# A long convolution whose products become the stationary operand, with repeated x brought by ScalarE's queue

**Trace summary.** How to read it: one execution, slowest core, us unless ns; L and a number is a source line. 1 busy time by engine, 2 the same in 40 slices (tenths; PEclk the granted TensorE clock), 3 DMA queues, 4 the chain that set the end, 5 groups by cost and what they waited for, 6 DMA issues and landing times. The chain is left out here.

```text
span 2229.7 us, 27676 instructions
## 1 busy us (share of the span) xinstructions
PE 1922.6 (86%) x9393; PEld 1403.5 (63%) x9394; DVE 1275.3 (57%) x1784; ACT 757.0 (34%) x1302; POOL 466.6 (21%) x388
## 2 busy tenths in 40 slices
PE   2788888888599999999977777774599999999996
PEld 2333333333478888888855555553489998789875
DVE  4777787775423323233359999997444444444442
ACT  2366666668311212121142112112233333333331
POOL 3212122200000000000037667650202202220211
PEclk7799999999789999999989999997699999999998
DMA  6333333330110101000022324315224424442431
GB/s 186 65 68 63 63 63 66 60 61 2 57 57 0 57 0 56 0 0 0 0 68 68 81 81 87 76 35 208 78 98 127 115 71 128 128 135 77 128 92 19
DMA packets 65640, 157.54 MB, mean 71 GB/s; under 512 B 13961, under 2 KB 20329, under 8 KB 65545
## 3 DMA queue, kind: packets, MB, share of 16 engines
q1 hardware_dynamic: 55000, 135.05, 22.0%
q0 software_dynamic: 8960, 18.89, 4.5%
q10 hardware_dynamic: 1584, 2.36, 0.5%
HBM read 113.51 MB, written 19.14 MB: 59 GB/s over the span
## 5 line engine op out<-in xcount | busy, mean ns | idle before, releaser
L445 DVE TENSOR_REDUCE a_maxima<-a_ring 128x2 f32<-128x1024 f32 x256 | 300.4, 1219 | 22.6 <-PE a_ring L587 22.5
L360 ACT ACTIVATE a_weights<-a_score_ps 128x512 f32<-128x512 f32 x468 | 254.1, 595 | 162.2 <-PE a_score_ps L615 153.2
L1339 PE MATMUL c_y<-c_kv_hi,c_toeplitz 128*128 128x512 f32 x576 | 213.2, 454 | 72.0 <-DVE c_kv_lo L1226 71.2
L957 DVE TENSOR_TENSOR f_inter<-f_silu,f_gu_ps 128x512 f32<-128x512 f32 x64 | 44.0, 688 | 321.5 <-ACT f_silu L876 321.5
L1824 DVE TENSOR_TENSOR e_inter<-e_silu,e_unit 128x320 f32<-128x320 f32 (+1 forms) x88 | 50.9, 579 | 269.3 <-PE e_unit L1894 249.0
L1339 PEld LDWEIGHTS c_y<-c_kv_hi,c_toeplitz 128*128 128x128 f32 x576 | 117.5, 209 | 124.6 <-issue 88.6
L1745 POOL DMA_INDIRECT out<-e_y,r_add_rows x40 | 64.8, 1619 | 508.7 <-DVE e_y L1841 499.9
L1894 PE MATMUL e_unit<-e_x_hi,e_gu_hi 128*128 (+1 forms) x704 | 159.8, 349 | 11.9 <-issue 11.9
L876 ACT ACTIVATE f_silu<-f_gu_ps 128x512 f32<-128x512 f32 x64 | 38.3, 598 | 379.8 <-PE f_gu_ps L999 379.8
L1187 POOL TENSOR_TENSOR c_kv<-c_v_back,c_x_rows 128x512 f32<-128x512 f32 x128 | 146.8, 1158 | 86.6 <-PE c_y L1342 86.4
L1894 PE MATMUL e_unit<-e_x_hi,e_gu_lo 128*128 (+1 forms) x704 | 159.6, 349 | 0.0
(11 more groups left out here) (253 smaller groups left out, 3599.8 us busy)
## 6 DMA issues: line engine op xcount, KB each, us to landing
r_raw<-in_experts SPq DMA_DIRECT2D x64, 768.0 KB, 4.3
c_toeplitz<-k_split SPq DMA_DIRECT2D x32, 512.0 KB, 5.0
f_raw<-in_ffn SPq DMA_DIRECT2D x16, 768.0 KB, 6.8
c_x_rows<-in_ctx_rows SPq DMA_DIRECT2D x32, 256.0 KB, 2.6
a_ctx_raw<-in_ctx SPq DMA_DIRECT2D x8, 512.0 KB, 3.8
a_stack0q<-a_qk_hi SPq DMA_DIRECT2D x64, 64.0 KB, 2.3
a_stack1k<-a_qk_hi SPq DMA_DIRECT2D x64, 64.0 KB, 2.3
a_stack1q<-a_qk_hi SPq DMA_DIRECT2D x64, 64.0 KB, 2.3
```

Of the source, the lines that this page charges most:

```text
L360: act.activation(weights[:, step % 2, 2 * u + half, :], score_ps[:, (2 * pair + half) % BANKS, :], ACT.Exp, scale=SCALE).then_inc(exp_done, 1)
L445: dve.tensor_reduce(maxima[:, h // 8, :, h % 8 // 2, tc], unit_banks(("max", m, i)), AX.X, ALU.max).then_inc(taken, 1)
L957: dve.tensor_tensor(inter[:, par, :], silu[:, par, :], gu_ps[:, bank(g, t, m), 1, :], ALU.mult).then_inc(mult_done, 1)
L1339: mm = pe.matmul(y_ps[:, par, lc, :], toeplitz[:, slot, part, cols], products[:, par, mc, :], start=(mc == k == 0), stop=(mc == lc and k = ...
```

**Timings so far.**

| | us |
|---|---|
| profiled execution, its own time | 2231.53 |
| its span | 2229.7 |
| before the first product of the convolution (1137 to 1172) | 35 |
| the 32 filters (1172 to 1503) | 331 |
| the end of the convolution (1503 to 1518) | 15 |
| VectorE's sum over eight, mean of one, 4 for each filter | 1.13 |
| VectorE's product of y and x, mean, 4 for each filter | 0.68 |
| VectorE's low part, mean, 1 for each filter | 1.50 |
| GpSimd's products, mean, 4 for each filter | 1.14 |
| GpSimd's low part, mean, 2 for each filter | 1.53 |

**Task.**

```python
# num_heads = 8, H = 32, L = 512, fft_size = 2 * L, B = 8, D = 256
vr = v.reshape(B, H, num_heads, L)              # v = layernorm(x)
x1r = x1.reshape(B, H, num_heads, L)            # x1 = x2 = ctx_2048
x2r = x2.reshape(B, H, num_heads, L)
kv = vr[:, :, :, None, :] * x2r[:, :, None, :, :]
k_f = jnp.fft.rfft(k.astype(jnp.float32), n=fft_size)
y = jnp.fft.irfft(jnp.fft.rfft(kv, n=fft_size) * k_f[None, :, None, None, :], n=fft_size)[..., :L]
skip = bias.astype(jnp.float32).reshape(H, num_heads)[None, :, :, None, None]
y = y + kv * skip
out = jnp.einsum('bhijl,bhil->bhjl', y, x1r)
...
x = x + _L0_xattn_ref(_layernorm(x, axis=-1), ctx_2048, ...)
x = x + _L0_ffn_ref(_layernorm(x, axis=-1), ...)
x = x + _L1_xattn_ref(_layernorm(x, axis=-1), L1_xattn_k, fside_S2_0, ctx_2048, ctx_2048, 8)
x = x + _L1_ffn_ref(_layernorm(x, axis=-1), ...)
```

**Change tried.** TensorE now holds 128 columns of products (two batches of 64) as weights and streams the filter's Toeplitz matrix, cut to 512, 384 and 256 columns for the three split chunks and 128 for the exact one. The result has (batch, i, j) on the partitions and time along them. x must then be repeated over eight partitions: four transfers of 256 KB for each filter, issued by ScalarE, bring it from the untransposed context (`spread`). The sum over eight is a matmul with a 128x32 matrix of ones and zeros, four of which write one PSUM bank. ScalarE copies the sum out, SyncE stores it to memory, and after each half of the filters the rows are loaded back as tiles and added to the residual. The skip term is worked out tile by tile in the layout of the residual, with one more float32 matmul for each of 16 tiles. The flip, the second copy `v_back` and the transposes at the end are gone; the time within a chunk is reversed by the write of the normalized tile. All 32 filters are unrolled. The host passes the context in one more order (`ctx_heads`).

```diff
-        SLOTS = 4
-        SPLIT = TC - 1
+        SLOTS, XSLOTS, BACKS, YBANKS = 4, 2, 4, 5
+        PAIRS, SPLIT = B // 2, TC - 1
         v_t = sb("v_t", [P, TC, B * C])
-        v_back = sb("v_back", [P, TC, B * C])
-        x_rows = sb("x_rows", [P, SLOTS, 2, TC * B * NH])
-        flip = sb("flip", [P, P])
+        x_rows = sb("x_rows", [P, SLOTS, TC * B * NH])
+        x_spread = sb("x_spread", [P, XSLOTS, PAIRS, T])
         k_raw, k_hi, k_lo = sb("k_raw", [H, width]), sb("k_hi", [H, width], F32R), sb("k_lo", [H, width], F32R)
         toeplitz, diagonal = sb("toeplitz", [P, SLOTS, 2, T], F32R), sb("diagonal", [P, SLOTS, P])
         kv = sb("kv", [P, 2, TC, COLS])
         kv_hi, kv_lo = sb("kv_hi", [P, 2, SPLIT, COLS], F32R), sb("kv_lo", [P, 2, SPLIT, COLS], F32R)
-        prod, summed = sb("prod", [P, 2, COLS]), sb("summed", [P, TC, B, NH])
-        skip_rows = sb("skip", [P, C])
-        xvs = sb("xvs", [P, TC, B, NH])
-        skip_sum, skip_term = sb("skip_sum", [P, TC, B]), sb("skip_term", [P, TC, B, NH])
-        y_ps = ctx.enter_context(nc.psum_tensor("c_y", [P, 2, TC, COLS], F32))
+        prod = sb("prod", [P, 2, PAIRS, T])
+        summed = sb("summed", [P, 2, T])
+        pick, of_eight, eights = sb("pick", [P, 2 * 2 * NH]), sb("of_eight", [P, P // NH]), sb("eights", [P, P])
+        skip, shift = sb("skip", [P, CC]), sb("shift", [P, TILES])
+        ctx_tile, again, inner, outer_skip = sb("ctx_tile", [P, 2, T]), sb("again", [P, 2, T]), sb("inner", [P, 2, T]), sb("outer_skip", [P, T])
+        back = sb("back", [P, BACKS, T])
+        y_ps = ctx.enter_context(nc.psum_tensor("c_y", [P, YBANKS, T], F32))
+        sum_ps = ctx.enter_context(nc.psum_tensor("c_sum", [P, 2, T], F32))
+        skip_ps = ctx.enter_context(nc.psum_tensor("c_skip_ps", [P, T], F32))
...
+            def load_x(h):
+                if h >= SLOTS:
+                    sp.wait_ge(kv_done, TC * (h - SLOTS + 1))
+                sp.dma_start(x_rows[:, h % SLOTS, :], ctx_rows[h, :, :]).then_inc(x_landed[h % SLOTS], 16)
+            def load_k(h):
+                if h >= SLOTS:
+                    sp.wait_ge(y_full, PAIRS * (h - SLOTS + 1))
+                slot = h % SLOTS
+                sp.dma_start(diagonal[:, slot, :], bass.AP(k_padded.tensor, h * width, [[1, P], [1, P]])).then_inc(k_landed[slot], 16)
+                split = bass.AP(k_split.tensor, h * width, [[1, P], [H * width, 2], [1, T]])
+                sp.dma_start(toeplitz[:, slot, :, :].bitcast(F32), split).then_inc(k_landed[slot], 16)
+            def load_tile(n):
+                if n >= 2:
+                    sp.wait_ge(outer_done, n - 1)
+                b, cc = divmod(order[n], CC)
+                sp.dma_start(ctx_tile[:, n % 2, :], ctx_in[b, cc * P:(cc + 1) * P, :]).then_inc(tile_landed[n % 2], 16)
+            def store_rows(h):
+                sp.wait_ge(sum_taken, h + 1)
+                sp.dma_start(conv_rows[h, :, :], summed[:, h % 2, :]).then_inc(rows_stored[h // HALF_H][h % 2], 16)
+            def load_back(n):
+                if n % HALF_TILES == 0:
+                    for par in range(2):
+                        sp.wait_ge(rows_stored[n // HALF_TILES][par], 16 * HALF_H // 2)
+                if n >= BACKS:
+                    sp.wait_ge(back_added, n - BACKS + 1)
+                b, cc = divmod(order[n], CC)
+                src = bass.AP(conv_rows.tensor, (cc * HALF_H * P + 32 * (b // 2) + NH * (b % 2)) * T, [[P * T, HALF_H], [T, NH], [1, T]])
+                sp.dma_start(back[:, n % BACKS, :], src).then_inc(back_landed[n % BACKS], 16)
...
         @block.scalar
         def _(act):
+            def spread(h):
+                if h >= XSLOTS:
+                    act.wait_ge(prod_done, PAIRS * (h - XSLOTS + 1))
+                for pair in range(PAIRS):
+                    src = bass.AP(ctx_heads.tensor, (B * h + 2 * pair) * NH * T, [[T, 2 * NH], [0, NH], [1, T]])
+                    act.dma_start(x_spread[:, h % XSLOTS, pair, :], src).then_inc(spread_landed[h % XSLOTS], 16)
+            for h in range(XSLOTS):
+                spread(h)
             act.wait_ge(k_in, 16)
             act.activation(k_hi[:, :], k_raw[:, :], ACT.Copy).then_inc(k_hi_done, 1)
             ln.rstd_scalar(act)
-            def high(h, par, mc):
+            def take_turn(n):
+                act.wait_ge(ln.turned, n + 1)
+                act.activation(v_t[:, :, cols_of(n)], y_ps[:, n % 2, :].rearrange("p (tc c) -> p tc c", tc=TC), ACT.Copy).then_inc(ln.turn_taken, 1)
+            def high(h, mc):
                 act.wait_ge(kv_done, TC * h + mc + 1)
-                act.activation(kv_hi[:, par, mc, :], kv[:, par, mc, :], ACT.Copy).then_inc(kv_hi_done, 1)
-            for n in range(TILES):
-                act.wait_ge(ln.turned, n + 1)
-                act.activation(v_t[:, :, cols_of(n)], y_ps[:, 0, n % 2, :].rearrange("p (tc c) -> p tc c", tc=TC), ACT.Copy).then_inc(ln.turn_taken, 1)
+                act.activation(kv_hi[:, h % 2, mc, :], kv[:, h % 2, mc, :], ACT.Copy).then_inc(hi_done, 1)
+            def normalize_again(n):
+                if n == 0:
+                    act.wait_ge(shift_done, 1)
                 if n >= 2:
-                    back(act, n - 2)
+                    act.wait_ge(inner_done, n - 1)
+                t = order[n]
+                act.activation(again[:, n % 2, :], residual[:, t, :], ACT.Identity, bias=shift[:, t:t + 1], scale=ln.rstd[:, t:t + 1]).then_inc(again_done, 1)
+            def take_sum(h):
+                act.wait_ge(sum_full, h + 1)
+                if h >= 2:
+                    act.wait_ge(rows_stored[(h - 2) // HALF_H][h % 2], 16 * ((h - 2) % HALF_H // 2 + 1))
+                act.activation(summed[:, h % 2, :], sum_ps[:, h % 2, :], ACT.Copy).then_inc(sum_taken, 1)
+            for n in range(HALF_TILES):
+                take_turn(n)
+            for n in range(HALF_TILES, TILES):
+                take_turn(n)
                 if n >= TILES - SPLIT:
-                    high(0, 0, n - (TILES - SPLIT))
-            for n in range(TILES - 2, TILES):
-                back(act, n)
-            for mc in range(SPLIT):
-                high(1, 1, mc)
-            with act.Fori(1, H // 2) as i:
-                for par in range(2):
-                    for mc in range(SPLIT):
-                        high(2 * i + par, par, mc)
+                    high(0, n - TILES + SPLIT)
+            normalize_again(0)
+            for h in range(H):
+                if h + 1 < H:
+                    high(h + 1, 0)
+                    high(h + 1, 1)
+                if 1 <= h < H - 1:
+                    spread(h + 1)
+                if h:
+                    take_sum(h - 1)
+                if h + 1 < TILES:
+                    normalize_again(h + 1)
+                if h + 1 < H:
+                    high(h + 1, 2)
+            take_sum(H - 1)
...
+            def outer(h, mc):
+                v = v_t[:, mc, :].rearrange("p (b c) -> p b c", b=B)[:, :, h * NH:(h + 1) * NH]
+                x = x_rows[:, h % SLOTS, :].rearrange("p (tc b c) -> p tc b c", tc=TC, b=B)[:, mc, :, :]
+                pool.tensor_tensor(kv[:, h % 2, mc, :].rearrange("p (b i j) -> p b i j", b=B, i=NH),
                                    v.unsqueeze(3).broadcast_to([P, B, NH, NH]),
+                                   x.unsqueeze(2).broadcast_to([P, B, NH, NH]), ALU.mult).then_inc(kv_done, 1)
+            def low(h, mc):
+                pool.wait_ge(hi_done, SPLIT * h + mc + 1)
+                pool.tensor_tensor(kv_lo[:, h % 2, mc, :], kv[:, h % 2, mc, :], kv_hi[:, h % 2, mc, :].bitcast(F32), ALU.subtract).then_inc(lo_done, 1)
+            for h in range(H):
+                if h == 0:
+                    pool.wait_ge(ln.turn_taken, HALF_TILES)
+                if h == HALF_H:
+                    pool.wait_ge(ln.turn_taken, TILES)
+                pool.wait_ge(x_landed[h % SLOTS], 16 * (h // SLOTS + 1))
+                if h >= 2:
+                    pool.wait_ge(y_full, PAIRS * (h - 1))
+                outer(h, 0)
+                outer(h, 1)
+                low(h, 0)
+                outer(h, 2)
+                low(h, 1)
+                outer(h, 3)
...
+            dve.scalar_tensor_tensor(shift[:, :], ln.meanvar[:, :, 0], -1.0, ln.rstd[:, :], ALU.mult, ALU.mult).then_inc(shift_done, 1)
+            for n in range(TILES):
+                if n >= 2:
+                    dve.wait_ge(ln.turned, n - 1)
+                backwards = ln.normed[:, n % 2, :].rearrange("p (tc l) -> p tc l", tc=TC)[:, :, ::-1]
+                t = order[n]
+                dve.tensor_scalar(backwards, residual[:, t, :].rearrange("p (tc l) -> p tc l", tc=TC), ln.meanvar[:, t, 0:1], ln.rstd[:, t:t + 1],
+                                  ALU.subtract, ALU.mult).then_inc(ln.norm_done, 1)
+            dve.wait_ge(ln.const_ready, 4)
```

(191 more changed lines are left out.)

124 lines of the change are left out of this document (9 added, 115 removed).

**Forecast.** TensorE was to bound the convolution after VectorE, its filters taking 331 us, as long as before. With 12 us gained ahead of them and 4 us of stalls, 2231 - 12 + 4 = 2223 us, range 2198 to 2264.

**Effect.** Faster: a run takes 2.5% less time than it did.

The changed kernel takes 2173.72 us (median of 4 runs, 2172.18 to 2176.41), the kernel before beside it 2229.57 us. The ratio is 0.975, 95% interval 0.9734 to 0.9767: 56 us faster. The profiled execution has a span of 2170.4 us against 2229.7.

A forecast was written before the change was run, and what follows sets the result against it.

The forecast's parts named there:

- That VectorE bounds before and TensorE after: Long convolution: VectorE, busy 99.66 of 100.00 us, sets the old pace; with its sums over eight columns removed, TensorE sets it.
- What is left to VectorE: Each convolution filter: four products, one low part and, for 16 filters, three passes over a tile, some 7 to 8 us.
- TensorE's work of 9.9 us a filter: Convolution matmuls of one filter: 7.3 us of 512-, 384- and 256-column products, 1.5 diagonal, 1.1 for the sum over eight.
- The 0.86: Skip sum on TensorE in the convolution: 0.86 us more in each of 16 filters.
- the new sum over eight: Four new 32-column products on TensorE per filter, overlapping like those of attention: 8 records, 1.1 us.
- the 24 products shorter than 512 columns: 12 products of 384 and 12 of 256 columns per filter, each costing its weight load, 0.19 us.
- the four diagonal products: TensorE's diagonal products in each convolution filter: two weight loads each, 1.5 us together.
- The start, 35 to 23 us: Time before the convolution's first product: 35.00 us become about 23, with one ScalarE copy per tile and no flips.
- The end, about as long: End of the convolution: 15 us of transposes become a store, eight loads and additions, about as long.
- Four us added for stalls: Added to the forecast time of the whole kernel: 4 us for small stalls.
- The way to slower, that the repeated x lands late and holds up each filter: Convolution transfers, about 2.2 MB per filter: repeated x 1 us late each time gives near 2255 us; slower had chance 0.36.

**Why the prediction was wrong.**

The forecast was 2223 us, 8 us less than before, with a range down to 2198; 2173.72 was measured. That the pace passes from VectorE to TensorE was right; TensorE's work for a filter was put far too high. So the forecast had the whole gain ahead of the filters, while 44.3 of the convolution's 55.4 us came in them.

**The main cause of the gain.** VectorE's four sums over eight columns, 1.13 us each, set the old pace of 10.3 us a filter. With these sums cut to an eighth of their reading in the old kernel, and nothing turned round, the convolution took 313.7 instead of 380.1 us and a filter 8.38 us. With such sums put back into the new kernel, beside everything that it does, 31 of the 56 us were lost again (2205.21 us), VectorE was busy 100.00 of 100.00 us, and TensorE waited for it. The change moves the sum to TensorE, where it costs 1.17 us a filter, and TensorE, which waits for 0.2 us in all from 1180 to 1440 us, sets 9.25 and 8.41 us. Not all of the gain is these sums. Of the convolution's 55.4 us, 28.2 were lost with them back, 11.1 are the shorter start and end, and the 16 that remain by subtraction were not taken apart by a run; the change also takes other work from VectorE, which in the old kernel had four instructions for the skip term and the result in every filter (2.5 us), and has the skip term in half of the filters now.

**That VectorE bounds before and TensorE after: right.** In the new kernel PE is busy 99.80 of 100.00 us at a granted clock of 1.00, which is 2.4 GHz; before it stood at 79.01 of 100.00 and 0.91. What is left to VectorE, forecast at 7 to 8 us a filter, is 67.69 of 100.00 us, some 6.3 us a filter.

**TensorE's work of 9.9 us a filter, and 0.86 more in 16 of them: the step that failed.** It is 8.41, and 9.25 with the skip term. The 0.86 was right (0.85 measured), the new sum over eight too (1.1 against 1.17). What was too long were the 24 products shorter than 512 columns, priced at 0.19 us each as if their weight load were a floor, and the four diagonal products, priced at two such loads each, 1.5 us for a filter. By starts in the trace, a product of 384 columns takes 0.18 us and one of 256 takes 0.12; three of 512, 384 and 256 columns each and the diagonal one together take 1.81 us for a pair of batches, where the forecast had 2.2. For a filter the shorter products take 3.6 us where 4.6 were forecast; the diagonal ones, with the 512-column products that follow each of them, 3.7 where 4.2 were. With the sum over eight, that makes 9.9 - 8.41 = 1.5 us a filter, 48 us over 32 filters, nearly the whole miss of 49; the smaller terms below partly cancel.

The wrong 0.19 came from dividing a share of the span by a count: 401 us of the experts' first matmul by 2112 products. That group has two widths, and the page of the profile says so ("+1 forms"):

```profile
L1894 PE MATMUL e_unit<-e_x_hi,e_gu_hi 128*128 (+1 forms) x704 | 159.8, 349 | 11.9 <-issue 11.9
```

The trace of the kernel before shows them apart, in PE's timeline of two experts; four products in each row:

```profile
1702.49 0.75 PE L1894 MATMUL e_unit<-e_x_lo,e_gu_hi 128*128 x4
1703.07 0.75 PE L1894 MATMUL e_unit<-e_x_hi,e_gu_hi 128*128 x4
```

```profile
2121.49 1.07 PE L1894 MATMUL e_unit<-e_x_hi,e_gu_hi 128*128 x4
2122.39 1.07 PE L1894 MATMUL e_unit<-e_x_hi,e_gu_lo 128*128 x4
```

Four products start 0.58 to 0.59 us before the next four, 0.147 each; VectorE's reads of their output there have 320 columns, in 48 of its 88 such reads; the other 40 have 512. Four in 0.90 to 0.91 us are 0.227 each, the distance of 512 columns. The 0.19 lies between the two and is no price for either; that it comes near the 190 ns of a load record is chance, and 0.147 is already shorter than that record, so the load could not be a floor of 0.19. This could have been read without a run. Scaled from 0.147 for 320 columns, 384 and 256 columns come to 0.18 and 0.12: 3.5 us a filter instead of 4.6, 33 us less over 32 filters, and a forecast of 2190 us from this step alone.

There seems to be a floor, but a lower one, of some 0.1 us for a product: with the 12 products of 256 columns cut to 128, a filter took 8.33 us instead of 8.41, where columns alone would have given 7.8. Whether the weight load makes it stays open.

**The start, 35 to 23 us: nearly right.** The time to the first product fell by 9.2 us, not 12. The flips and second copies are gone as forecast, but ScalarE first issues eight transfers, 5.22 us, and the norm's square root waits behind them. When SyncE issued them, the norm's reciprocal came 3.3 us sooner after the start, the first product 4.1 us sooner (13.3 us less than before the change), and the convolution was 2.3 us shorter.

**The end, about as long: right.** 14.8 us against 16.7.

**Four us added for stalls: hardly any seen.** TensorE waits 0.2 us from 1180 to 1440 us, and one filter of the first half is 0.49 us late.

**The way to slower, that the repeated x lands late and holds up each filter: it did not come.** The volume was as forecast (0.96 of the DMA engines' time at 248 GB/s, where the forecast took 224 as full), and VectorE did wait 47.7 us for the repeated x. But y has five banks, and TensorE works on while VectorE is late by up to 3.1 us. With 30 of the 32 filters' repeated x left out, the share fell to 0.52 and the convolution took 324.8 us, against 324.7. Nor does the queue matter: with all of these transfers on SyncE's queue the kernel took 2171.95 us.

**What to carry to other kernels.**

When the bound moves to another engine, the new time is that engine's sum, so price it from the distance between starts of the same shape in the timeline; never from a mean or a share over a group that the profile marks as having several forms. A nearly full DMA share, or a long total of waits on an engine with slack, is no bound until the engine that sets the pace waits for it. Put the suspected load back with the same access pattern: the same sum read in a row was too light to show anything. And start what the critical chain needs ahead of a burst of issues on the same engine.

**What the runs showed of the hardware.**

- VectorE's sum over eight of 128x512 took 1.13 us (median) where the summed elements lie eight apart, and 0.675 us where they lie in a row, with the same number of elements read and written.
- VectorE's addition of two SBUF tiles of 128x512 took 0.69 us when GpSimd was idle (end of the convolution), 1.12 us beside GpSimd's products, and a mean of 1.55 us for the nine of 1210 to 1310 us in the run with the strided sums put back; its product with one operand in PSUM stayed at 0.68 to 0.69 in all. The page "GPSIMD Engine Reference" of the Trainium skill, section "Specifications", states that GpSimd shares its SBUF interfaces with VectorE, with contention for VectorE's instructions that have two SBUF inputs. The trace agrees with that split; why the same addition took 1.12 in one kernel and 1.55 in the other stays open.
- Weight loads of 128 columns, recorded with 188 ns, start 0.11 us apart when the products between them are short.
- Four float32 matmuls with 32 columns of weights and 512 moved columns (eight records in 1.06 us) made a filter 1.17 us longer; one full-width float32 matmul of the skip term made it 0.85 us longer.
